# A fill ring of seven PSUM banks for the first layer, and a second layer that follows by 50 ticks instead of 64

## The diff under test

The first 40 chunks use banks 4, 5, 6, 0, 1, 2, 3 in turn and eight buffers `cv8`, which lie where the second layer's weights `m2_t` go; later chunks use three banks and four buffers as before. The load of `m2_t` moves from tick F0 + 1 to tick F0 + 43, behind the 40th silu. The second layer runs 50 ticks behind the first instead of 64, and all that `y_done` places moves with it.

```diff
-LAG = 2
+LAG = 50
 W1T = HC * NP
-FT = HC * (NP + LAG)
+FT = HC * NP + LAG
+NF1 = 40
+W1_BANK = [(4, 5, 6, 0, 1, 2, 3)[f % 7] if f < NF1 else 4 + f % 3 for f in range(W1T)]
+W1_PREV = [max((g for g in range(max(f - 8, 0), f) if W1_BANK[g] == W1_BANK[f]), default=None) for f in range(W1T)]
+def cv_prev(f):
+    if f < NF1:
+        return f - 8 if f >= 8 else None
+    return f - 4 if f >= NF1 + 4 else None
 def y_done(p, tt):
-    return HC * (p + LAG) + (HC * tt + HC - 1) // NTT[p]
+    return HC * p + LAG + (HC * tt + HC - 1) // NTT[p]
...
+    cv4, _ = alloc("cv4", [128, 4, 384], F32, at=xv_off)
+    cv8, _ = alloc("cv8", [128, 8, 384], F32, at=gate_off + 16384)
+    def cv(f, n):
+        return cv8[:, f % 8, 0:n] if f < NF1 else cv4[:, f % 4, 0:n]
...
-                if tick == NS + 1:
+                if tick == F0 + NF1 + 3:
                     E.wait_ge(s_mm, NS)
+                    E.wait_ge(s_silu, NF1)
                     E.dma_start(out=m2_t[:].bitcast(BF16), in_=m2_d).then_inc(s_m2l, 16)
...
-                    if f >= 4:
-                        E.wait_ge(s_silu, f - 3)
-                    E.activation(cv[:, f % 4, 0:n], ps[:, 4 + f % 3, 0:n], AF.Copy, scale=cw[:, 3 * hc:3 * hc + 1]).then_inc(s_tap, 1)
+                    if cv_prev(f) is not None:
+                        E.wait_ge(s_silu, cv_prev(f) + 1)
+                    E.activation(cv(f, n), ps[:, W1_BANK[f], 0:n], AF.Copy, scale=cw[:, 3 * hc:3 * hc + 1]).then_inc(s_tap, 1)
...
-                    if f >= 3:
-                        E.wait_ge(s_st2, f - 2)
+                    if W1_PREV[f] is not None:
+                        E.wait_ge(s_st2, W1_PREV[f] + 1)
+                    elif W1_BANK[f] < 4:
+                        E.wait_ge(s_ev, NS - 1 + W1_BANK[f] // 2)
                     for kc in range(DC):
-                        mm = E.matmul(ps[:, 4 + f % 3, 0:w], m1_t[:, hc, 128 * kc:128 * kc + 128], k3w[p % 2][:, kc, 0:w],
+                        mm = E.matmul(ps[:, W1_BANK[f], 0:w], m1_t[:, hc, 128 * kc:128 * kc + 128], k3w[p % 2][:, kc, 0:w],
                                       start=(kc == 0), stop=(kc == DC - 1))
...
-                p, hc = divmod(f, HC)
-                p -= LAG
+                p, hc = divmod(f - LAG, HC)
...
                             if y == 0:
                                 E.wait_ge(s_ev, NS)
+                                E.wait_ge(s_st2, NF1)
                                 E.wait_ge(s_m2l, 16)
```

More of the change, by code:

```diff
@@ L212, in build_program @@
     yt, _ = alloc("yt", [128, 2, D], F32, at=acc_off + 14 * 4096)
-    cv, _ = alloc("cv", [128, 4, 384], F32, at=xv_off)
+    cv4, _ = alloc("cv4", [128, 4, 384], F32, at=xv_off)
+    cv8, _ = alloc("cv8", [128, 8, 384], F32, at=gate_off + 16384)
     abt, _ = alloc("abt", [128, 4, 384], U16, at=x1_off + 8 * 2048)
@@ L624, in _ @@
                     E.wait_ge(s_tap, f + 1)
-                    E.scalar_tensor_tensor(cv[:, f % 4, 0:n], ps[:, 4 + f % 3, 1:n + 1], cw[:, 3 * hc + 1:3 * hc + 2], cv[:, f % 4, 0:n],
+                    E.scalar_tensor_tensor(cv(f, n), ps[:, W1_BANK[f], 1:n + 1], cw[:, 3 * hc + 1:3 * hc + 2], cv(f, n),
                                            ALU.mult, ALU.add).then_inc(s_st1, 1)
@@ L645, in _ @@
                     E.wait_ge(s_st1, i + 1)
-                    E.scalar_tensor_tensor(cv[:, i % 4, 0:n], ps[:, 4 + i % 3, 2:n + 2], cw[:, 3 * hc + 2:3 * hc + 3], cv[:, i % 4, 0:n],
+                    E.scalar_tensor_tensor(cv(i, n), ps[:, W1_BANK[i], 2:n + 2], cw[:, 3 * hc + 2:3 * hc + 3], cv(i, n),
                                            ALU.mult, ALU.add).then_inc(s_st2, 1)
@@ L883, in _ @@
                             E.wait_ge(s_add, ADDS[-1])
-                    E.activation(hs[p % 3][:, hc, 0:n], cv[:, i % 4, 0:n], AF.Silu, bias=convb[:, hc:hc + 1]).then_inc(s_silu, 1)
+                    E.activation(hs[p % 3][:, hc, 0:n], cv(i, n), AF.Silu, bias=convb[:, hc:hc + 1]).then_inc(s_silu, 1)
                 c = ABS_AT.get(tick)
```

## What the kernel has to compute

```python
# x: (4, 8192, 1024)
x = x + layernorm(attn(layernorm(x)))     # nine gate matmuls, shifted values, sum of products
x = x + layernorm(ffn(layernorm(x)))

def ffn(x):
    h = bit_linear(x, w1)                 # 1024 -> 4096; ternary weights, x rounded to 8 bits per token
    h = depthwise_conv1d(h, conv_w, conv_b)   # 3 taps along the tokens
    h = silu(h)
    return bit_linear(h, w2)              # 4096 -> 1024; h rounded by its largest value per token
```

## Baseline

| | |
|---|---|
| median of the timed runs | 2229.07 us |
| profiled execution, and its span | 2245.52 us, 2244.0 us |
| TensorE busy | 2056.6 us (92%) |
| VectorE busy | 1590.5 us (71%) |
| ScalarE busy | 1070.5 us (48%) |
| second-layer matmuls (L1063) | 489.3 us in 2048, two to a step |
| granted TensorE clock of the profiled core | 0.980 |

### Its profile

How to read it: one execution, slowest core, us unless ns; L and a number is a source line. 1 busy time by engine, 2 the same in 40 slices (tenths; PEclk the granted TensorE clock), 3 DMA queues, 4 the chain that set the end, 5 groups by cost and what they waited for, 6 DMA issues and landing times.

```text
span 2244.0 us, 34727 instructions; the slowest of 8 cores (2199.2 to 2244.0 us)
## 1 busy us (share of the span) xinstructions
PE 2056.6 (92%) x10280; PEld 993.6 (44%) x10386; DVE 1590.5 (71%) x2326; ACT 1070.5 (48%) x1525; POOL 523.6 (23%) x855
## 2 busy tenths in 40 slices
PE   1998997899998999999999666999999999999998
PEld 0443443344443444444444322455555555555553
DVE  3236653387753698848995789788788788788782
ACT  0222323576755566556663675444444444444430
POOL 1000000265412465115651243101101101100111
PEclk9999998999999999999999998999999999999999
DMA  9898999999999799999986421111211111211112
GB/s 198 231 215 239 237 234 178 328 323 322 329 264 316 247 295 303 297 290 315 315 304 219 132 85 48 44 53 39 53 53 38 54 53 38 53 49 38 39 57 75
DMA packets 183844, 392.78 MB, mean 175 GB/s; under 512 B 82566, under 2 KB 91094, under 8 KB 177000
## 3 DMA queue, kind: packets, MB, share of 16 engines
q1 hardware_dynamic: 147736, 278.29, 42.1%
q10 hardware_dynamic: 34048, 91.27, 11.2%
q0 software_dynamic: 1872, 20.97, 6.0%
HBM read 308.03 MB, written 86.02 MB: 176 GB/s over the span
## 4 chain that ended last, share of the span: by engine, by line
PE 64%; DMA 14%; DVE 6%; issue 6%; SPq 4%; ACT 3%; POOL 1%; ACTq 0%; DVEq 0%; POOLq 0%
PE ps L1010 26%; PE ps L1063 18%; PE ps L1025 16%; DMA wf<-w_prep 4%; SPq L356 3%; DMA gate_t<-gw_dram 3%; DMA vr<-v_dram 2%; PE ps L996 2%; DMA x1T<-pr 1%; DMA v_dram<-gr 1%; DVE cv L646 1%; DMA gate_t<-gate_prep 1%; ACT gr L843 1%; DMA x1T<-x_dram 1%; ACT cv L870 1%
## 5 line engine op out<-in xcount | busy, mean ns | idle before, releaser
L1010 PE MATMUL ps<-gate_t,x1T 128*128 128x512 bf16 x4513 | 1000.5, 381 | 31.4 <-DMA gate_t<-gw_dram 16.8
L1010 PEld LDWEIGHTS ps<-gate_t,x1T 128*128 128x128 bf16 x4608 | 451.5, 98 | 578.0 <-issue 43.9
L1025 PE MATMUL ps<-k3w,m_t 128*128 128x386 bf16 (+1 forms) x2816 | 516.0, 328 | 63.5 <-DVE cv L646 62.9
L1063 PE MATMUL ps<-m_t,hs 128*128 128x512 fp8e4 x2048 | 489.3, 379 | 0.0
L843 ACT ACTIVATE gr<-ps 128x1024 bf16<-128x1024 f32 x288 | 290.6, 1016 | 361.5 <-PE ps L1010 296.4
L870 ACT ACTIVATE cv<-ps,cw_s 128x384 f32<-128x384 f32 (+1 forms) x352 | 200.4, 569 | 437.5 <-PE ps L1025 437.5
L1025 PEld LDWEIGHTS ps<-k3w,m_t 128*128 128x128 fp8e4 x2816 | 273.5, 99 | 295.2 <-issue 108.5
L620 DVE TENSOR_TENSOR pr<-gr,vr 128x1024 bf16<-128x1024 bf16 x256 | 175.8, 687 | 221.2 <-ACT gr L843 181.0
L625 DVE SCALAR_TENSOR_TENSOR cv<-ps,cw_s,cv 128x384 f32<-128x384 f32 (+1 forms) x352 | 210.5, 598 | 148.8 <-ACT cv L870 147.6
L1063 PEld LDWEIGHTS ps<-m_t,hs 128*128 128x128 bf16 x2048 | 200.0, 98 | 205.5
L640 DVE TENSOR_TENSOR acc<-acc,pr 128x1024 f32<-128x1024 f32 x224 | 272.5, 1217 | 0.0
(11 more groups left out here) (101 smaller groups left out, 1459.2 us busy)
## 6 DMA issues: line engine op xcount, KB each, us to landing
vr<-v_dram SPq DMA_DIRECT2D x288, 256.0 KB, 9.7
wf<-w_prep SPq DMA_DIRECT2D x128, 512.0 KB, 10.6
gate_t<-gw_dram SPq DMA_DIRECT2D x27, 2048.0 KB, 13.0
gate_t<-gate_prep POOLq DMA_DIRECT2D x9, 2048.0 KB, 19.6
gw_dram<-gate_t ACTq DMA_DIRECT2D x9, 2048.0 KB, 16.1
xt<-x_tm SPq DMA_DIRECT2D x32, 512.0 KB, 9.7
x_dram<-acc ACTq DMA_DIRECT2D x32, 512.0 KB, 8.0
xt<-x_dram SPq DMA_DIRECT2D x32, 512.0 KB, 3.7
```

What stands on the lines that cost most here:

```text
L1010: mm = E.matmul(ps[:, u + h, :], x1T[:, t % 9, kc, :], gate_t[:, unit % 2, kc, 512 * h:512 * h + 512], start=(kc == 0), stop=(kc == DC - 1))
L1025: mm = E.matmul(ps[:, 4 + f % 3, 0:w], m1_t[:, hc, 128 * kc:128 * kc + 128], k3w[p % 2][:, kc, 0:w], start=(kc == 0), stop=(kc == DC - 1))
L1063: mm = E.matmul(ps[:, u + h, :], hs[p % 3][:, kc, 128 * tt:128 * tt + 128], m2_t[:, kc, 512 * h:512 * h + 512], start=(kc == 0), stop=(kc ...
```

## Measured

Slower: a run takes 1.3% more time than it did.

The changed kernel took 2259.28 us (median), the kernel before 2236.53 us beside it: ratio 1.0126 with a 95% interval of 1.0084 to 1.0167. The forecast was 2233 us with a range of 2203 to 2258. The ratio compares fast executions alone (medians 2229.87 and 2257.92 us): three of seven before (2390 to 2549 us) and one of seven after (2598 us) fell in a slower state, in which the one after shows a granted clock of 0.81 to 0.83.

The account below looks back on a forecast made before the run. TensorE was taken to bound the steady state, and VectorE's own work the last part of the fill. Gains of 12 + 7 + 7 = 26 us against 31 us of stalls made it 5 us slower: 2233 us, range 2203 to 2258.

Parts of the forecast that it names:

- the mechanism and place of the stall: Second layer, tick 59 of each period: the 29th step waits 3.3 us for the eighth piece, cast that same tick.
- VectorE's gaps in the first 40 ticks shrink: First part of the fill: seven banks let TensorE and ScalarE run ahead, winning 12 of about 20 us of VectorE's gaps.
- The second term: End of the fill, where VectorE sets the pace: the second layer starts inside it, winning 7 + 7 us.
- The third term: Nine periods: TensorE stalls about 3.5 us in each, with the delay handed on, for the eighth cast; 31 us given back.
- The forecast's rival: Quantising stretches: stalled TensorE feeds VectorE late, nine periods lose 8 us each, about 2274 us; slower by over 2%: 0.05.

## Afterwards

### Why the prediction was wrong, and what held

A tick holds one first-layer chunk and, once the second layer runs, three of its steps; 32 ticks make a period. VectorE casts the rounded values of a period in eight pieces, the last at tick 59, and each step of the second layer needs its piece. The ring is the seven PSUM banks of the first 40 chunks; the fill is the time until the second layer keeps TensorE busy. All times of this section are of core 4.

**The main cause.** With the second layer 50 ticks behind the first, its steps catch up with VectorE's rounding: TensorE stands 37.2 us for casts that were never waited for before. With the same ring and 53 ticks that wait is 0, and the feed-forward part of one core takes 979.7 us instead of 1022.4 us (995.7 us before the change): the timed ratio goes from 1.0126 to 0.9939. With the 50 ticks alone and no ring it is 1.0154. So three ticks decide 42.7 us; with 53 ticks the change gains 16.0 us, and with 50 it loses 26.7.

**What held: the mechanism and place of the stall.** It was read from the old trace that tick 59 of each period would wait for the eighth cast of the same tick; the wait is there in all nine later periods, 2.64 us in eight of them and 2.40 in the ninth, where the first layer's chunks are of 256 tokens. That the waits of a period add up to 3.48 us against 3.5 forecast is in part luck: the forecast had one wait of 3.3 us at the eighth piece, and the runs show 2.64 us there and 0.24 and 0.60 us at the two pieces ahead of it, which it did not foresee.

**The first step that failed: "VectorE's gaps in the first 40 ticks shrink", 12 us won by the ring.** They should have brought the eighth cast of the first period 12 us closer to the first chunk. It ended 167.05 us after it before the change, and 166.34 us after it with the change: 0.7 us won. The last casts of that period, before and then after (the first chunks start at 1215.8 and 1217.8 us):

```profile
1382.30 0.55 DVE L777 CAST hs<-hs 128x1536 bf16<-128x1536 int16 x1
```

```profile
1383.59 0.55 DVE L794 CAST hs<-hs 128x1536 bf16<-128x1536 int16 x1
```

With the ring and the old 64 ticks it ended after 164.2 us (with 53 ticks after 163.8, so the stall itself holds VectorE up by some 2 us in the first period) and the feed-forward part took 993.2 us instead of 995.7 (ratio 0.9992): the ring by itself wins 2.5 us, and only 0.6 of it up to the first transpose. VectorE's gaps end with ScalarE's first convolution tap of a chunk, and the step took it that ScalarE was late because TensorE's banks were. ScalarE was indeed waiting for TensorE, 17.6 us; but its program has, in each tick, the tap of a chunk and then the silu of the chunk two before, and that silu needs VectorE's last tap. With more banks ScalarE went on to that wait and stood there (6.3 us before, 23.3 us after), and VectorE's wait stayed (16.9 and 16.4 us). The timeline after the change, ScalarE and VectorE in the fill, shows it:

```profile
1253.83 0.61 ACT L901 ACTIVATE hs<-cv,convb_s 128x384 bf16<-128x384 f32 x1 [2.03 <-DVE cv L663]
...
1256.08 0.61 ACT L901 ACTIVATE hs<-cv,convb_s 128x384 bf16<-128x384 f32 x1 [1.18 <-DVE cv L663]
...
1256.64 1.24 ACT L958 ACTIVATE acc<-acc,c_bm,c_am 128x1024 f32<-128x1024 f32 x1
...
1257.98 1.15 ACT L961 ACTIVATE acc<-acc,exps_s 128x1024 f32<-128x1024 f32 x1
...
1259.03 0.56 ACT L887 ACTIVATE cv<-ps,cw_s 128x384 f32<-128x384 f32 x1
...
1259.69 0.62 DVE L642 SCALAR_TENSOR_TENSOR cv<-ps,cw_s,cv 128x384 f32<-128x384 f32 x1 [0.98 <-ACT cv L887]
```

ScalarE is idle 2.03 and 1.18 us at the silu, and then, when it has two layer-norm passes to do, VectorE is idle for want of the next tap. With the silu two ticks later in ScalarE's order and the same seven banks, VectorE's wait fell from 16.4 to 7.0 us and the time to the first transpose by 10.0 us: with seven banks, the order of one engine's program held the time. Whether the later silu would win as much with three banks, no run shows. The Trainium skill, PSUM — Partial Sum Buffer, section "Engine vs sequencer instructions", says that ScalarE's and VectorE's queues are strictly first in, first out; the rows above agree, the tap of 1259.03 us starts only behind the silu and both layer-norm passes.

**The second term mis-sized: the gain of beginning earlier, 14 us forecast, 9.7 us measured.** The forecast counted it from the end of that eighth cast, where 28 steps of the second layer would be done. From there to the last matmul the core took 828.7 us before and 856.1 us after, and 37.1 us of the latter are lost in the later periods (next paragraph): 856.1 - 37.1 = 819.0, 9.7 us less than before. Of the missing 4.3 us an estimate puts 2.7 on the clock: right behind the wait for that cast, 7.8 us run at a mean of 0.65, and 7.8 * 0.35 = 2.7. The windows of one core there, after the change, with TensorE's waits of 2.53 us (up to 1371.67) and 3.40 us (up to 1384.29) for the sixth and the eighth cast:

```profile
1371.60:1376.00 4.40, 4.33 (x15) 1.98 (x16) 4.33 (x6) 1.52 (x3) 0.00 (x0) 0.62 0.13 51
...
1384.20:1392.00 7.80, 7.71 (x28) 3.48 (x29) 2.43 (x4) 1.08 (x2) 0.02 (x1) 0.65 0.01 2
```

With the ring, going from 64 to 53 ticks, where no cast is waited for, won 13.5 us (993.2 to 979.7).

**The third term mis-sized: the stall, 31 us forecast, 37.1 us measured.** From the transposes of the second period to those of the last, nine periods later, the core takes 743.1 us before and 780.2 us after the change (with 53 ticks 743.0). Their first and last rows, before and then after:

```profile
1407.97 0.33 PE L1037 MATMUL ps<-identb_s,mfin 128*128 128x128 bf16 x3
...
2151.11 0.28 PE L1037 MATMUL ps<-identb_s,mfin 128*128 128x128 bf16 x2
```

```profile
1417.80 0.33 PE L1056 MATMUL ps<-identb_s,mfin 128*128 128x128 bf16 x3
...
2198.03 0.28 PE L1056 MATMUL ps<-identb_s,mfin 128*128 128x128 bf16 x2
```

That is 4.1 us a period and not 3.5. A usual one takes 89.12 us instead of 85.16, 3.96 us more, although its listed waits make only 3.48. Matmuls without a wait overlap in the trace (the six of three steps are listed as 1.46 us, and the next row starts 1.29 us behind their start), and each of the three waits also costs this overlap of 0.17 us; that is an estimate, 3.48 + 3 * 0.17 = 3.99. One period takes 90.80 us: the clock falls behind its last wait. The forecast's rival, 8 us a period because VectorE would be fed late, did not come, though VectorE does wait 3.31 us for the tap behind the stall.

In sum the forecast was -12 - 14 + 31 = +5 us, and one core measured -0.7 - 9.7 + 37.1 = +26.7 us. Of the miss of 21.7 us, 11.3 are the gain that the ring did not bring, 4.3 the smaller gain of beginning earlier and 6.1 the larger stall. (The forecast's 2233 and its rival's 2274 us are 1 us below what their own terms add up to from 2229.07; nothing hangs on it.)

### What to carry to other kernels

When a second stage is moved closer behind a first, put the tick at which each piece is made beside the tick at which it is now read, at the worst piece: here three ticks more turned a ratio of 1.0126 into 0.9939. Before giving an engine more buffers, look for what it would wait for next: here ScalarE, which runs one fixed order, went on to the next wait in that order: its wait for TensorE fell from 17.6 to 1.7 us, and its wait for VectorE rose from 6.3 to 23.3.

### What the runs showed of the hardware that was not expected

The same wait does not cost the same each time. In eight later periods of the changed kernel TensorE stands 2.64 us for the eighth piece, behind waits of 0.24 and 0.60 us that are the same in each. On core 4 the chunk behind the wait took 1.47 us seven times and 2.53 us once. Two of these waits and the chunks behind them:

```profile
1565.36 1.02 PE L1082 MATMUL ps<-m_t,hs 128*128 128x512 fp8e4 x4 [2.64 <-DVE hs L794]
1566.22 1.47 PE L1044 MATMUL ps<-k3w,m_t 128*128 128x386 bf16 x8
...
1743.60 1.02 PE L1082 MATMUL ps<-m_t,hs 128*128 128x512 fp8e4 x4 [2.64 <-DVE hs L794]
1744.45 2.53 PE L1044 MATMUL ps<-k3w,m_t 128*128 128x386 bf16 x8
```

The granted clock was 1.00 behind the first (window 1565.36 to 1571 us) and 0.68 behind the second (1743.6 to 1749 us). On all eight cores 14 of the 64 such waits were followed by a chunk of 2.32 to 2.69 us. In the first period the wait of 2.53 us was followed by a slow chunk on four cores of eight, the one of 3.39 to 3.99 us on seven. On core 4 these chunks took 2.23 and 2.78 us instead of 1.47: part of the time was at the lower level, 1.2 GHz. So the length of the wait does not by itself settle here whether the clock falls; what does was not tested. With 53 ticks the clock was 1.00 from just before the second layer's first step on (1348 to 1420 us). The Trainium skill, TensorE: Matmul & The Clock Gate, section "What's actually happening", says that the clock is gated by default and that activity releases it; the trace agrees so far as these low stretches lie right behind waits, but most waits of 2.64 us brought none.
